# Spacing the loads of the last twelve experts' weights in a one-core transformer block with 32 experts

## The chip, the cores and the metric

The kernel runs on one core of one Trainium2 chip. The metric is the device time of one execution in microseconds (us), the median of several runs of the same kernel. Besides the timed runs there is one profiled execution, whose trace gives the start and the length of every instruction and the time from the issue of a DMA to its landing.

## The reference, cut to what matters

Four sequences of 512 tokens with 256 features pass through causal attention with 16 heads and then through a mixture of experts; the second half is what the change touches.

```
x = x + layernorm(attention(layernorm(x)))
h = layernorm(x);  n = w_norm * h * rsqrt(mean(h*h) + 1e-6)
p = softmax(n @ w_router);  w_topk, sel = top_k(p, 4)             # 32 experts, 4 for each token
buf[e] = the first 128 tokens that chose expert e
y[e] = (silu(buf[e] @ w_gate[e]) * (buf[e] @ w_up[e])) @ w_down[e]  # 256 -> 176 -> 256
out[token] += w_topk * y[e][slot]
out += sigmoid(n @ w_shared_gate) * shared_expert(n)
x = x + layernorm(h + out)
```

## The kernel before, in words

TensorE, VectorE, ScalarE, GpSimd and SyncE each run an instruction stream written out by hand, and semaphores join them. Attention goes batch by batch and fills the first 400 us or so. Meanwhile GpSimd scatters each token's normalized row into a DRAM table, slots_dram, with 128 rows for each expert.

Then come the 32 experts, one step each. For expert e:

- SyncE loads the 128 rows of the expert (`load_rows`, 136 KB, L396) into one of four row buffers. The tile is called OT in the trace, since it lies in that memory.
- TensorE transposes the rows of expert e+3 (`rows_transposed`, L845), multiplies those of e+2 by gate and up weights (`hidden`, L852), transposes the hidden activations of e+1 (L858) and multiplies those of e by the down weights (`outputs`, L866). These four pieces are one turn of its loop.
- VectorE scales the result by the routing weight into one of eight buffers (`weighted`, L1487; the buffers are the tiles act_sb and V, four each) and takes the token numbers and the weights out of the row buffer of expert e+2 (`meta`, L1473 and L1474).
- GpSimd adds the scaled rows into a DRAM accumulator by token number with an indirect DMA (`add`, L543).

There are three accumulators, acc0 to acc2. Up to expert 17 the adds take them in turn; from expert 18 on the even experts go to acc0 and the odd ones to acc1 (`ADDS`, with `BY_THREE` = 18). Rows of two experts may name the same token, so an add into an accumulator waits until the earlier add into it has landed. All adds go through GpSimd's one queue in the order of the experts.

The weights of an expert are two loads, gate and up (352 KB, L390) and down (192 KB, L393). `NW` = 20 experts have a place for them, and those are loaded before the step of expert 0. The weights of expert 20 + n go to the place of expert n, so they can be loaded once TensorE is through with expert n (`gu_full`, `d_full`).

SyncE's own loop over e, around L427, sets the order of all these loads. In each turn it waits until TensorE has transposed the rows of expert e and VectorE has done `meta(e)`, then issues the row load of expert e+4 into the same buffer. In turns 23 to 26 it also brings back a quarter of acc2 each (512 KB, L435, the tile probs), which has been complete since expert 17. In turns 2 to 13 it loads the weights of one expert each, 20 to 31 (L437 to L441). A load that SyncE issues goes into one queue behind all earlier ones of its own.

After the last adds SyncE loads acc0 and acc1 in quarters (L446, tile weights). TensorE sums all three accumulators in PSUM (L889), with 20 matmuls on zeros (L901) between acc2 and the other two, and VectorE and ScalarE do the last layernorm, batch by batch.

Of the kernel before, what the change touches and what calls it, by code (L numbers as in the profile page):

```python
# [13 lines left out]
E, TOPK, F, CAP = 32, 4, 176, 128  # L14
# [117 lines left out]
def landed(e):  # L132

    return (ADDS[ACC_OF[e]].index(e) + 1) * 16
# [23 lines left out]
def sandwich_kernel(nc, x, wqkv, wo, wn, wr, swgu, swd, wgu, wd, consts, out):  # L158
# [8 lines left out]
    with ExitStack() as ctx:  # L167
# [8 lines left out]
        def sem(name):  # L176
            return ctx.enter_context(nc.semaphore(name))
# [116 lines left out]
        NW = 20  # L294
# [34 lines left out]
        xt_full, xt_drained, gu_full, esil_ready = sem("xt_full"), sem("xt_drained"), sem("gu_full"), sem("esil_ready")  # L329
        act_ready, at_full, at_drained, d_full, y_ready = sem("act_ready"), sem("at_full"), sem("at_drained"), sem("d_full"), sem("y_ready")  # L330
# [33 lines left out]
        def _(sp):  # L364
# [24 lines left out]
            def load_gate_up(e):  # L389
                sp.dma_start(wgu_at[e % NW], wgu[e, :, :]).then_inc(wgu_loaded[e % NW], 16)  # L390

            def load_down(e):
                sp.dma_start(wd_at[e % NW], wd[e, :, :]).then_inc(wd_loaded[e % NW], 16)  # L393

            def load_rows(e, r):
                sp.dma_start(xe[:, r, :], slots_dram[e * CAP:e * CAP + CAP, :]).then_inc(xe_loaded[r], 16)  # L396
# [30 lines left out]
            for e in range(E):  # L427
                if e + NR < E:
                    sp.wait_ge(xt_full, e + 1)
                    sp.wait_ge(weight_ready, e + 1)  # L430
                    load_rows(e + NR, e % NR)
                if THIRD_AT <= e < THIRD_AT + B:
                    sp.wait_ge(acc_added[2], landed(BY_THREE - 1))
                    b = e - THIRD_AT
                    sp.dma_start(third[:, TB * b * H:TB * (b + 1) * H].rearrange("p (t f) -> p t f", f=H),  # L435
                                 acc_dram[2][0:T, :].rearrange("(t p) f -> p t f", p=P)[:, TB * b:TB * b + TB, :]).then_inc(third_loaded, 16)
                if e >= 2 and e - 2 + NW < E:  # L437
                    sp.wait_ge(gu_full, e - 1)
                    load_gate_up(e - 2 + NW)
                    sp.wait_ge(d_full, e - 1)  # L440
                    load_down(e - 2 + NW)  # L441


            def load_sum(i, b):
# [1126 lines left out]
```

## Time and profile before

| what | us |
|---|---|
| median of 3 timed runs | 552.98 |
| their lowest and highest | 551.78, 553.3 |
| the profiled execution, its own time | 555.98 |
| its span, from the first to the last instruction | 552.7 |
| busy in that span: TensorE matmul | 507.8 (92%) |
| VectorE | 352.1 (64%) |
| ScalarE | 264.8 (48%) |
| GpSimd | 193.0 (35%) |

Shares of busy time are means over the whole span. The change lies in the stretch of the experts, about 424 to 523 us of it, so the rows further down are nearly all from that stretch. PE is TensorE, PEld its weight load, DVE VectorE, ACT ScalarE, POOL GpSimd and SP SyncE; an engine's name with a q (SPq, POOLq) means its queue. Times in the rows are us from the start of the span. "x4" after a row means that four instructions stand in it.

### The profile page before, as it was taken

To read this page: it belongs to the slowest core of one execution; us is meant where nothing else is said; L and a number is where in the kernel's file an instruction comes from. 1 tells how busy PE (TensorE), PEld (TensorE's weight loads), DVE (VectorE), ACT (ScalarE), POOL (GpSimd) and SP (SyncE) were. 2 spreads that over 40 slices of the span, in tenths; PEclk is the share of its full clock that TensorE was granted. 3 is DMA by queue.
4 is the path that set the end of the run, shared out by engine and by line. 5 is a ranking of instruction groups with operands and counts; after the bars stand their busy time and mean duration, and the time that the engine had idled before them with its cause. 6 is when DMAs were issued, how large, how long until landed. Compare 5 with 4: busy or idle time off the path is not lost.

```text
span 552.7 us, 9151 instructions
## 1 busy us (share of the span) xinstructions
PE 507.8 (92%) x3047; PEld 368.0 (67%) x3047; DVE 352.1 (64%) x1076; ACT 264.8 (48%) x493; POOL 193.0 (35%) x281
## 2 busy tenths in 40 slices
PE   7998989899998999999899999999798999999982
PEld 3866657696666889666688966678476666777431
DVE  6597736778679677867966786758641344444137
ACT  2637752275783237578322756850520544444114
POOL 4202420211333721133372113356055355565412
PEclk8999999999999999999999999999999999999987
DMA  8991000000000210000011070096601699777674
GB/s 293 359 375 48 2 1 0 2 1 0 1 2 33 95 56 0 0 0 0 23 67 49 2 261 1 1 276 176 173 20 43 171 297 289 134 148 191 95 256 152
DMA packets 42980, 56.57 MB, mean 102 GB/s; under 512 B 4391, under 2 KB 33997, under 8 KB 42816
## 3 DMA queue, kind: packets, MB, share of 16 engines
q1 hardware_dynamic: 35264, 47.59, 27.3%
q0 software_dynamic: 7680, 8.53, 8.3%
q8 instruction: 19, 0.31, 0.2%
q14 instruction: 17, 0.14, 0.1%
HBM read 34.34 MB, written 26.35 MB: 110 GB/s over the span
## 4 chain that ended last, share of the span: by engine, by line
PE 45%; DVE 17%; DMA 11%; issue 5%; ACT 4%; DVEq 0%; POOL 0%; ACTq 0%; POOLq 0%; SPq 0%
PE ps L584 9%; PE ps L655 5%; PE ps L628 4%; PE ps L606 4%; DMA OT<-slots_dram 4%; DMA acc_dram<-V,tok 3%; PE ps L669 3%; PE ps L680 3%; PE ps L852 3%; DMA acc_dram<-act_sb,tok 3%; DVE stats L1162 2%; PE ps L781 2%; PE ps L708 2%; PE ps L866 2%; PE ps L713 1%
## 5 line engine op out<-in xcount | busy, mean ns | idle before, releaser
L1302 DVE TENSOR_REDUCE mx<-ps 128x4 f32<-128x1024 f32 (+2 forms) x96 | 95.1, 1040 | 21.9 <-PE ps L631 20.3
L508 POOL TENSOR_SCALAR_AFFINE_SELECT probs<-probs 128x256 f32<-128x256 f32 x128 | 50.7, 408 | 141.8 <-ACT probs L999 127.2
L486 POOL DMA_INDIRECT slots_dram<-xn,slot x64 | 63.1, 986 | 37.5 <-issue 37.5
L999 ACT ACTIVATE probs<-ps 128x896 f32<-128x896 f32 x64 | 57.5, 917 | 12.1 <-PE ps L655 10.4
L628 PE MATMUL ps<-KTe,QT 128*128 128x256 f32 (+3 forms) x128 | 44.5, 360 | 1.2 <-ACT KTo L973 1.0
L852 PE MATMUL ps<-weights,act_sb 128*128 128x352 f32 x128 | 43.3, 460 | 0.3 <-ACT act_sb L1087 0.3
L669 PE MATMUL ps<-probs,V 128*32 128x128 f32 (+3 forms) x512 | 38.6, 436 | 1.3 <-POOL probs L508 1.3
L628 PE MATMUL ps<-KTo,QT 128*128 128x256 f32 (+3 forms) x128 | 39.6, 321 | 0.0
L1087 ACT ACTIVATE act_sb<-ps,wn_sb 128x128 f32<-128x128 f32 x64 | 19.9, 364 | 37.2 <-PE ps L845 37.2
L655 PE MATMUL ps<-QT,KTe 128*128 128x512 f32 (+3 forms) x128 | 34.4, 350 | 2.8 <-ACT QT L1012 2.0
L584 PE MATMUL ps<-xnT_high,swgu_high 128*128 128x512 f32 x88 | 36.7, 417 | 0.2
L920 ACT ACTIVATE probs<-ps 128x512 f32<-128x512 f32 x20 | 12.0, 598 | 49.8 <-PE ps L584 49.8
L584 PE MATMUL ps<-xnT_low,swgu_high 128*128 128x512 f32 x88 | 34.8, 395 | 0.0
L584 PE MATMUL ps<-xnT_high,swgu_low 128*128 128x512 f32 x88 | 34.7, 395 | 0.0
L543 POOL DMA_INDIRECT acc_dram<-act_sb,tok x16 | 24.8, 1553 | 28.0 <-DVE act_sb L1487 25.9
L655 PE MATMUL ps<-QT,KTo 128*128 128x512 f32 (+3 forms) x128 | 34.0, 346 | 0.0
L1481 DVE TENSOR_TENSOR OT<-probs,ps 128x176 f32<-128x176 f32 x32 | 10.8, 338 | 35.7 <-ACT probs L1097 35.7
L1162 DVE BATCH_NORM_STATS2 stats<-ps 128x6 f32<-128x256 f32 x32 | 11.8, 421 | 31.9 <-PE ps L889 18.9
L543 POOL DMA_INDIRECT acc_dram<-V,tok x16 | 24.8, 1547 | 18.1 <-DVE V L1487 11.7
L606 PE MATMUL ps<-swd_sb,act_sb 128*128 128x256 f32 x128 | 31.0, 380 | 0.1
L574 PE MATMUL ps<-ident_b 128*128 128x512 bf16 x112 | 27.9, 380 | 3.2 <-DVE probs L1234 3.2
L631 PE MATMUL ps<-tri_b,ident_b 128*128 128x128 bf16 (+2 forms) x176 | 30.8, 249 | 0.0
(187 smaller groups left out, 1132.9 us busy)
## 6 DMA issues: line engine op xcount, KB each, us to landing
weights<-in_wgu SPq DMA_DIRECT2D x32, 352.0 KB, 6.0
slots_dram<-probs SPq DMA_DIRECT2D x1, 4352.0 KB, 20.6
acc_dram<-act_sb SPq DMA_DIRECT2D x2, 2176.0 KB, 21.3
OT<-slots_dram SPq DMA_DIRECT2D x32, 136.0 KB, 3.5
weights<-acc_dram SPq DMA_DIRECT2D x8, 512.0 KB, 8.4
weights<-in_wd SPq DMA_DIRECT2D x20, 192.0 KB, 6.3
probs<-in_wd SPq DMA_DIRECT2D x12, 192.0 KB, 5.2
acc_dram<-probs SPq DMA_DIRECT2D x4, 512.0 KB, 3.1
```

What stands on the lines that cost most here:

```text
L486: nc.gpsimd.indirect_dma_start(slots_dram, bass.IndirectOffsetOnAxis(ap=slot[:, t, k:k + 1].bitcast(u32), axis=0), xn[:, t, :], None, boun ...
L508: last = nc.gpsimd.affine_select(out=v, in_=v, compare_op=ALU.is_ge, fill=nothing, base=0, pattern=[[0, 2], [1, P]], channel_multiplier=-1)
L543: nc.gpsimd.indirect_dma_start(acc_dram[ACC_OF[e]], bass.IndirectOffsetOnAxis(ap=tok[:, e % NY:e % NY + 1], axis=0), y[e % NY], None, comp ...
L584: last = mm(z[:, n * S:n * S + S], swgu_sb[i][:, k, o:o + P], xnT[j][:, k, :], start=(k, i, j) == steps[0], stop=(k, i, j) == steps[-1])
L606: last = mm(ps_of(ph, "down")[:, t * H:t * H + H], act[c][:, t * P:t * P + P], swd_sb[:, c, :], start=c == 0, stop=c == SC - 1)
L628: mm(z[:, n * stride:n * stride + keys], QT[:, 2 * c + hh // 2, t * P:t * P + P], KT[hh % 2][:, 2 * c + hh // 2, 0:keys], start=n % both = ...
L631: last = mm(diagonal[:, first:first + both, :], ident_b[:, :], tri_b[:, None, :].to_broadcast([P, both, P]), start=False, stop=True)
L655: last = mm(z[:, o:o + w], kt[:, kb * P:kb * P + P], qt[:, kb * P:S], start=True, stop=True)
L669: last = mm(z[32 * j:32 * j + 32, kb * P:S], V[:, kb, (4 * c + j) * (HD + 1):(4 * c + j) * (HD + 1) + 2 * HD], p, start=kb == 0, stop=kb = ...
L852: last = mm(bank(1, r % 2)[:, 0:2 * F], xeT[:, r % 2, k, :], wgu_sb[e % NW][:, k, :], start=k == 0, stop=k == KH - 1)
L999: o = go(pA[c % 2][:, heads[0], :], z[:, 0:896], ACT.Exp)
L1302: v.tensor_reduce(mx[:, t, 4 * c + heads[0]:4 * c + heads[0] + n], z, AX, ALU.max).then_inc(drained[ph.slot("max", c, i)], 1)
```

## The change

In place of one expert's weights in each of the turns 2 to 13, SyncE loads one expert's weights in each even turn from 2 to 24. The weights of expert 20 + n go out in turn 2n + 2. The waits ahead of them, the places they go to and the semaphores they count up are the same, and so are the number and the sizes of the loads.

```diff
-                if e >= 2 and e - 2 + NW < E:
-                    sp.wait_ge(gu_full, e - 1)
-                    load_gate_up(e - 2 + NW)
-                    sp.wait_ge(d_full, e - 1)
-                    load_down(e - 2 + NW)
+
+                n = e // 2 - 1
+                if e % 2 == 0 and 0 <= n < E - NW:
+                    sp.wait_ge(gu_full, n + 1)
+                    load_gate_up(n + NW)
+                    sp.wait_ge(d_full, n + 1)
+                    load_down(n + NW)
```

## Rows read from the trace of the kernel before

**Rows 1.** The chain that ended last, first half of the experts: start, us, what.
```profile
437.87 4.72 DMA OT<-slots_dram
...
446.13 4.76 DMA OT<-slots_dram
```

**Rows 2.** The same chain, second half of the experts and what follows them.
```profile
485.30 4.87 DMA acc_dram<-act_sb,tok
...
490.93 4.40 DMA acc_dram<-V,tok
...
496.08 5.04 DMA acc_dram<-V,tok
...
518.67 3.82 DMA acc_dram<-V,tok
...
528.99 3.69 PE ps L889 x4
```

**Rows 3.** Timeline of TensorE, the down matmuls of experts 3, 17 and 18.
```profile
441.01 1.03 PE L866 MATMUL ps<-weights,act_sb 96*128 96x256 f32 x4
...
480.46 1.03 PE L866 MATMUL ps<-probs,act_sb 96*128 96x256 f32 x4
...
482.95 1.03 PE L866 MATMUL ps<-probs,act_sb 96*128 96x256 f32 x4
```

**Rows 4.** Stretches: PE, PEld, DVE, ACT, POOL busy (count), PE clock, DMA share, GB/s.
```profile
442.00:474.00 32.00, 29.79 (x135) 19.63 (x135) 13.39 (x62) 13.47 (x44) 17.48 (x12) 1.00 1.08 281
474.00:485.00 11.00, 11.00 (x54) 8.12 (x53) 5.43 (x26) 5.52 (x18) 6.19 (x4) 1.00 0.62 102
...
492.00:504.00 12.00, 12.00 (x60) 8.90 (x59) 5.71 (x28) 5.83 (x20) 6.66 (x5) 1.00 1.01 268
...
525.00:532.00 7.00, 4.96 (x8) 2.04 (x9) 0.00 (x0) 0.00 (x0) 0.00 (x0) 0.80 0.96 312
```

**Rows 5.** DMA issues from 437 to 470 us: count, KB each, median us to landing.
```profile
weights<-in_wgu SPq DMA_DIRECT2D x11, 352.0 KB, 6.0
...
OT<-slots_dram SPq DMA_DIRECT2D x12, 136.0 KB, 5.0
...
acc_dram<-act_sb,tok POOLq DMA_INDIRECT x8, 6.9
```

**Rows 6.** DMA issues from 474 to 489 us.
```profile
OT<-slots_dram SPq DMA_DIRECT2D x6, 136.0 KB, 2.7
acc_dram<-act_sb,tok POOLq DMA_INDIRECT x4, 3.8
```

**Rows 7.** DMA issues from 490 to 503 us.
```profile
acc_dram<-V,tok POOLq DMA_INDIRECT x4, 5.1
acc_dram<-act_sb,tok POOLq DMA_INDIRECT x1, 4.3
```

**Rows 8.** Timeline of SyncE and GpSimd, first and last weight loads, first add.
```profile
435.75 0.32 SPq L396 DMA_DIRECT2D OT<-slots_dram  x1
435.98 1.57 POOL L543 DMA_INDIRECT acc_dram<-act_sb,tok  x1 [11.44 <-DVE act_sb L1487]
436.12 0.42 SPq L390 DMA_DIRECT2D weights<-in_wgu  x1
...
466.75 0.46 SPq L393 DMA_DIRECT2D probs<-in_wd  x1
```

**Rows 9.** DMA issues from 436 to 436.3 us, and from 469 to 470 us.
```profile
acc_dram<-act_sb,tok POOLq DMA_INDIRECT x1, 6.3
...
acc_dram<-V,tok POOLq DMA_INDIRECT x1, 5.0
```

**Rows 10.** Timeline of VectorE, SyncE and TensorE: last scaled result, turn 24, expert 31.
```profile
513.14 0.48 DVE L1487 TENSOR_SCALAR V<-ps,wslot 128x256 f32<-128x256 f32 x1 [0.38 <-PE ps L866]
...
494.73 0.32 SPq L396 DMA_DIRECT2D OT<-slots_dram  x1
...
508.72 1.35 PE L852 MATMUL ps<-weights,act_sb 128*128 128x352 f32 x4
```

## The prediction

> **What bounds the kernel now.** I read first the chain of work that ended last, then the timelines of TensorE and GpSimd, then the stretches with their DMA share, and last the landing times of the DMAs. The chain shows that the experts have two limits, one after the other.
>
> In the first half the chain runs through row loads [rows 1]: TensorE stands until the rows of an expert land. The reader is to see how long one turn of that ring is. The row load issued at 437.87 lands 4.72 us later, and the row load that hangs on it three steps further goes out at 446.13. That is 8.26 us, of which 8.26 - 4.72 = 3.54 us are TensorE, VectorE and the issue. Where nothing is waited for, a step takes 2.49 us (expert 17 to 18: 482.95 - 480.46 [rows 3]), so three take 7.47, and a row load is free as long as it lands within 7.47 - 3.54 = 3.93 us. Beside the weight loads it takes 5.0 us in the median of twelve [rows 5]; after them 2.7 us [rows 6]. From expert 3 to expert 18 the fifteen steps take 482.95 - 441.01 = 41.94 us, where 15 x 2.49 = 37.35 would do. So **4.6 us** are lost [rows 3]. This is what the weight loads cost today.
>
> In the second half the chain runs through the adds into DRAM [rows 2]. From expert 18 on two accumulators take turns, so every second add waits for the one before the last to land. Add 18 lands after 4.87 us and the next one into its accumulator starts at 490.93, 0.76 us behind the landing. Two steps are 4.98 us, so an add that lands within 4.98 - 0.76 = 4.22 us costs nothing. Alone it takes 3.8 us [rows 6]; beside the four loads of acc2 it takes 4.3 to 5.1 [rows 7], and the adds fall behind. Add 31 starts at 518.67 [rows 2], though its rows were ready at 513.14 + 0.48 = 513.62 [rows 10]. So a step saved before add 18 is worth its full length at the end only if the chain from add 18's start to add 31's landing, 518.67 + 3.82 - 485.30 = 37.19 us [rows 2], stays as long as it is.
>
> The DMA share says how much room there is. It is 1.08 over the stretch of the weight loads, 0.62 behind it, and 1.01 beside the loads of acc2 [rows 4]. A row load and an add thus cost 0.62 x 2.49 = 1.5 us of DMA time a step. A step beside the weights takes (3.54 + 5.0) / 3 = 2.85 us [rows 1, 5] and so 1.08 x 2.85 = 3.1 us of DMA time, which leaves 1.6 us for one expert's weights.
>
> **The change, part by part.** No instruction is added or removed: the same 24 loads leave SyncE's queue, with the same waits. Those waits are on TensorE's work for expert n in turn 2n + 2, n + 2 turns old or older, so they are passed at once and hold up no row load behind them. Issuing costs SyncE 0.42 us a load [rows 8] as before; SyncE has most of a step to spare, which hides it. GpSimd's queue issues the same adds; only what it meets in the DMA engines is other.
>
> *Term 1, the first half.* Over two steps the DMA now has 2 x 1.5 + 1.6 = 4.6 us of work in 4.98 us: a share of 0.93, no longer over 1. But the row load of an odd turn still stands behind the weights of the turn before. The trace has exactly one such case with nothing queued ahead: row load at 435.75, weights at 436.12 [rows 8], next row load at 437.87, landing at 442.59 [rows 1]. It lands 6.84 us behind the even row's issue. That first stall stays: with a bound of 3.93 it is 4.72 - 3.93 = 0.79 us. Later the odd row goes out a full step after the even one, so it takes 6.84 - 2.49 = 4.35 us and stalls TensorE by 4.35 - 3.93 = 0.42 us. A stalled step lengthens the ring of the next odd row as well, so that one is free; the stalls come every fourth step, at 8, 12 and 16 ahead of add 18. I take 0.79 + 3 x 0.42 = 2.05 us lost in place of 4.6: a **gain of 2.5 us** at add 18. Ends: no stall after the first (3.8 gained), or every such row at the measured 4.72 (0.79 four times, 1.4 gained).
>
> *Term 2, the chain of adds.* Four weight pairs, of turns 18 to 24, now fall into the second half; turns 20, 22 and 24 are issued about when adds 18, 20 and 22 go out, all of them into acc0, and the last two also meet the loads of acc2, where the share was already 1.01 [rows 4]. An add issued with one weight pair on a quiet queue is add 0, at 435.98: 6.3 us [rows 8, 9]. One issued some 3 us behind the last load of weights, at 466.75 [rows 8], is add 12, 5.0 us [rows 9]. Under a full queue they take 6.9 [rows 5]. So add 18 goes from 4.87 to 6.3, +1.4. Add 20 then comes 1.4 us later against its weights and goes from 4.40 to 5.0, +0.6. Add 22, later still, from 5.04 to the 5.1 of the loads of acc2, +0.1. The odd adds trail one step behind the even ones and are held by GpSimd's order. Sum: **2.1 us longer**. Ends: all adds as beside acc2's loads today, 0; add 18 and 20 at 6.3 and 22 at the 6.9 of the full queue, 5.2 (+1.4, +1.9, +1.9).
>
> *What is covered.* In turns 24 to 27 the row loads stand behind acc2's quarters and the last weights, and TensorE may lose 1 us or two there. That is covered: the last add starts 5 us after its rows are ready [rows 2, 10]. If the adds did not lag, it would count in full. The weights of expert 31 leave with turn 24, whose row load is at 494.73, and TensorE's last matmuls with gate and up weights start at 508.72 [rows 10]: 14 us for a load that lands after 6.0 us beside the others [rows 5].
>
> *The tail.* From the last landing to the end of the span 552.7 - 522.5 = 30.2 us pass, and the change leaves its instructions alone. The granted clock is 0.80 over 525 to 532 [rows 4], that is, at the lower level of 1.2 GHz for part of it, after TensorE had waited for the first quarters of acc0 and acc1. Four summing matmuls take 3.69 us there [rows 2]. Where that falls may move with the adds. At the higher level they would take about half, so I bound it at 1.8 us either way and take 0.
>
> **Sum:** -2.5 + 2.1 = -0.4 us against the profiled execution's 555.98 us (span 552.7, 3.3 us around it). That execution stands 3.0 us above the median; the same difference from the median gives 552.98 - 0.4 = **552.6 us**. About 0.3%, 1.66 us, is what a measurement of this kernel can tell from no change, so this is a forecast of none.
>
> **The rivals.**
>
> *Faster: the adds hardly notice.* For it: four loads of 512 KB in four steps raise an add only to 4.3 to 5.1 us [rows 7], and a weight pair of 544 KB every second step is half that traffic. Against it: add 0 met a single pair and took 6.3 [rows 9]. If adds 18, 20 and 22 land in 4.9, 4.8 and 5.1 us, the chain grows by 0.4 us, and if the odd rows land within 3.93 us, 3.8 us are gained: -3.4, **549.6 us**. The Trainium skill, page "DMA: Bandwidth & Descriptors", section "Queues, rings and completion order", speaks for this one: each DMA engine goes round the queues packet by packet, so an add waits for one packet of the loads at a time and not for all of them. By that rule the 6.3 and 6.9 us of the trace would be too long, so the trace bears it out only in part, and it gets no more than the chance below.
>
> *Slower: the adds meet the weights where only two accumulators are left.* Place: GpSimd's adds 18 to 24. For it: up to expert 17 three accumulators allow 3 x 2.49 - 0.76 = 6.71 us a landing, from 18 on 4.22, and the window with acc2's loads, full at 1.01, gets two more pairs of 1.6 us in five steps. Against it: a late add lies further behind its weights, so the delay limits itself. Price: the 5.2 us of the upper end, less the 2.5 of term 1: +2.7, **555.7 us**. It decides from the point where the landings of adds 18, 20 and 22 grow by over 2.5 + 1.66 = 4.2 us together.
>
> *It does nothing of the sort:* the weights of a late expert come too late for TensorE. For it there is only that turn 24 also brings a quarter of acc2; against it stands the margin of 14 - 6.0 = 8 us, the smallest of the twelve. The load would have to take over twice its present time; I put it at +2 us, 555 us.
>
> **How the numbers follow.** The forecast of no change, with its own range of 551.0 to 554.4 us, gets 0.46; the faster case 0.31; the slower one 0.19 and the late weights 0.04, together 0.23. The range reaches to near the two outer cases, 549.7 to 555.3 us, with one in ten left out on each side.
>
> **What would show it.** Step one is right if the steps from expert 3 to 18 take 38.4 to 40.6 us and the waits of L845 for rows fall to a few. Step two is right if the chain still runs through the adds from 18 on, with add 18 at 5.5 us or more to landing, and if 18's start to 31's landing takes 38 to 41 us. The prediction is wrong if that stretch stays at 37 us or less (then faster), if it goes over 42 (then slower), if the DMA share from 442 to 474 stays over 1, or if a wait of L852 for weights appears.

## The result, and the profile after

| | before | after |
|---|---|---|
| median, us | 552.98 | 555.56 |
| lowest and highest of 5 runs, us | 551.54, 553.30 | 554.81, 557.91 |
| the profiled execution, its own time, us | 555.98 | 554.81 |
| its span, us | 552.7 | 553.1 |

The ratio after to before is 1.0061, with a 95% interval of 1.0040 to 1.0082: the change makes the kernel slower by 2.6 us, over the 0.3% that can be told from no change. It lies 0.3 us above the forecast range, and beside the 555.7 us of the rival "the adds meet the weights where only two accumulators are left".

One caution first. The two profiled executions differ by only 0.4 us, and the profile of the changed kernel even has the lower time of its own. The kernel before was profiled in one of its longest executions: its last add starts 34.0 us ahead of the end (552.7 - 518.67 [rows 2]), against 31.7 us after the change (553.1 - 521.36, below), with the same instructions in that tail. So the stretch of the experts is compared on its own, and repeats of both kernels are among the experiments.

The stretches first, in the columns of [rows 4].

```profile
442.00:474.00 32.00, 31.89 (x154) 23.11 (x153) 14.84 (x68) 15.27 (x50) 19.87 (x13) 1.00 0.99 213
474.00:485.00 11.00, 11.00 (x53) 7.91 (x52) 5.67 (x27) 5.51 (x18) 6.44 (x5) 1.00 0.96 213
...
492.00:504.00 12.00, 9.02 (x42) 5.87 (x41) 3.89 (x19) 4.00 (x15) 3.56 (x3) 1.00 1.08 289
525.00:532.00 7.00, 4.71 (x10) 1.77 (x8) 0.00 (x0) 0.00 (x0) 0.00 (x0) 0.76 0.92 269
```

The reader is to see that the stretch with a full DMA share has changed its place. The DMA share of 442 to 474 fell from 1.08 to 0.99, and TensorE's busy time there rose from 29.79 to 31.89 us. The quiet stretch behind it is gone: 474 to 485 went from 0.62 to 0.96. From 492 to 504 the share rose from 1.01 to 1.08, TensorE's busy time fell from 12.00 to 9.02 us, and three GpSimd instructions stand where there were five.

TensorE's timeline: the down matmuls of experts 3, 18 and 28, and the three transposes that stood longest for their rows (in brackets the idle time and what ended it).

```profile
442.26 1.03 PE L868 MATMUL ps<-weights,act_sb 96*128 96x256 f32 x4
...
480.41 1.03 PE L868 MATMUL ps<-probs,act_sb 96*128 96x256 f32 x4
...
494.65 0.44 PE L847 MATMUL ps<-cst,OT 128*128 128x128 f32 x2 [0.75 <-DMA OT<-slots_dram]
...
498.31 0.44 PE L847 MATMUL ps<-cst,OT 128*128 128x128 f32 x2 [0.95 <-DMA OT<-slots_dram]
...
502.29 0.44 PE L847 MATMUL ps<-cst,OT 128*128 128x128 f32 x2 [1.27 <-DMA OT<-slots_dram]
...
509.03 1.03 PE L868 MATMUL ps<-weights,act_sb 96*128 96x256 f32 x4
```

Expert 3 to 18 now takes 480.41 - 442.26 = 38.15 us, 3.8 less than the 41.94 of [rows 3]. Expert 18 to 28 takes 509.03 - 480.41 = 28.6 us, where ten steps of 2.49 would take 24.9: 3.7 us of the gain are given back on TensorE alone, by waits for rows that stand nowhere in this stretch of the first profile of before.

GpSimd's adds: 18, 20, 22, 24 and 31.

```profile
482.77 1.55 POOL L545 DMA_INDIRECT acc_dram<-act_sb,tok  x1 [0.92 <-DVE act_sb L1489]
...
489.07 1.55 POOL L545 DMA_INDIRECT acc_dram<-V,tok  x1 [2.26 <-DMA acc_dram<-act_sb,tok]
...
496.98 1.55 POOL L545 DMA_INDIRECT acc_dram<-V,tok  x1 [4.52 <-DMA acc_dram<-V,tok]
...
504.95 1.55 POOL L545 DMA_INDIRECT acc_dram<-act_sb,tok  x1 [4.56 <-DMA acc_dram<-V,tok]
...
521.36 1.55 POOL L545 DMA_INDIRECT acc_dram<-V,tok  x1 [0.30 <-issue]
```

Add 18 starts 2.5 us earlier than before (482.77 against 485.30 [rows 2]), and add 31 starts 2.7 us later (521.36 against 518.67). From start to start that is 38.6 us in place of 33.4. The step from add 18 to add 20 takes 6.3 us, and the next two take 7.9 and 8.0, where 4.98 would be free. In the kernel before these three steps took 5.6, 5.2 and 5.8, so they are 5.6 us longer; from add 24 to add 31 it is 16.4 us in place of 16.8. The whole lengthening of 5.2 us thus lies in the landings of adds 18, 20 and 22. Landing times stand in the DMA issues, first of 438 to 482 us, then of 482 to 489, then of 489 to 499 (count, KB each, median us to landing).

```profile
weights<-in_wgu SPq DMA_DIRECT2D x8, 352.0 KB, 4.7
OT<-slots_dram SPq DMA_DIRECT2D x17, 136.0 KB, 3.7
...
acc_dram<-act_sb,tok POOLq DMA_INDIRECT x2, 4.9
...
probs<-acc_dram SPq DMA_DIRECT2D x4, 512.0 KB, 7.9
OT<-slots_dram SPq DMA_DIRECT2D x4, 136.0 KB, 6.4
weights<-in_wgu SPq DMA_DIRECT2D x1, 352.0 KB, 8.2
...
acc_dram<-V,tok POOLq DMA_INDIRECT x4, 7.2
```

In the first half a row load lands after 3.7 us, within the 3.93 that are free; beside the packed weights it was 5.0 [rows 5]. Adds 18 and 19 take 5.5 and 4.2 us (median 4.9). Then come the four quarters of acc2 and the last weights, and adds 20 to 23 take 7.2 us, 2.1 more than with the quarters alone [rows 7]; the row loads take 6.4. SyncE's timeline shows how they meet: a quarter of acc2 in each of two turns, and the weights of expert 31 right behind the second. The weights of expert 30 have gone out at 487.60, ahead of the first.

```profile
490.08 0.43 SPq L435 DMA_DIRECT2D probs<-acc_dram  x1
...
492.57 0.43 SPq L435 DMA_DIRECT2D probs<-acc_dram  x1
493.05 1.18 SPq L390 DMA_DIRECT2D weights<-in_wgu  x1
494.27 0.43 SPq L393 DMA_DIRECT2D probs<-in_wd  x1
```

The chain that ended last, from the meeting to the tail:

```profile
489.71 4.89 DMA OT<-slots_dram
494.79 7.45 DMA OT<-slots_dram
...
510.30 4.53 DMA acc_dram<-act_sb,tok x2
514.83 8.44 DMA acc_dram<-V,tok x3
523.29 4.42 DMA weights<-acc_dram
527.75 5.26 PE ps L891 x8
```

The row load of 494.79, issued right behind the last weights, lands after 7.45 us. As listed, the chain runs from 489.71 to 502.24 through row loads and TensorE and enters the adds only at add 26, by way of a scaled result of VectorE. The releasers in such a chain are inferred, and the timeline of VectorE and GpSimd shows that this one did not hold add 26:

```profile
505.03 0.48 DVE L1489 TENSOR_SCALAR act_sb<-ps,wslot 128x256 f32<-128x256 f32 x1 [0.40 <-PE ps L868]
...
510.09 0.48 DVE L1489 TENSOR_SCALAR V<-ps,wslot 128x256 f32<-128x256 f32 x1 [0.40 <-PE ps L868]
510.30 1.56 POOL L545 DMA_INDIRECT acc_dram<-act_sb,tok  x1 [1.95 <-DMA acc_dram<-act_sb,tok]
```

The first row scales the result of expert 26, which is ready at 505.51. The second, which the chain names, is that of expert 28 and still runs when add 26 starts at 510.30. Add 26 starts 1.57 us behind the landing of add 24 (504.95 + 3.78 = 508.73), just as in the kernel before (501.88 + 4.26 = 506.14, start at 507.71), and 4.8 us after its own rows were ready. From add 22 on every add starts 3.9 us or more after its rows are ready, and the last one 6.6 us, where it was 5.0 before. In the two repeats below (experiments 1 and 12) the chain runs through the adds all the way. So the adds alone set the end, and what TensorE loses behind expert 18 is covered by them.

### The profile page after: what moved, and what is told of

It reads as the page before. It is cut to its first block, busy times and chain, and to the rows that moved or that the text cites. A ratio compares the mean times of both kernels' runs of the same rounds, so it can differ in the third digit from the quotient of the medians.

```text
span 553.1 us, 9151 instructions
## 1 busy us (share of the span) xinstructions
PE 507.6 (92%) x3047; PEld 369.4 (67%) x3047; DVE 352.1 (64%) x1076; ACT 264.5 (48%) x493; POOL 192.9 (35%) x281
## 4 chain that ended last, share of the span: by engine, by line
PE 51%; DVE 16%; DMA 6%; issue 4%; ACT 4%; DVEq 0%; ACTq 0%; SPq 0%
PE ps L586 9%; PE ps L854 5%; PE ps L657 5%; PE ps L630 4%; PE ps L608 4%; PE ps L868 4%; PE ps L671 3%; PE ps L682 3%; DMA OT<-slots_dram 3%; DVE stats L1164 2%; PE ps L783 2%; PE ps L710 2%; DMA acc_dram<-V,tok 2%; PE ps L576 1%; PE ps L715 1%
## 5 line engine op out<-in xcount | busy, mean ns | idle before, releaser
L854 PE MATMUL ps<-weights,act_sb 128*128 128x352 f32 x128 | 43.2, 460 | 0.3 <-ACT act_sb L1089 0.3
L671 PE MATMUL ps<-probs,V 128*32 128x128 f32 (+3 forms) x512 | 38.6, 436 | 1.3 <-POOL probs L510 1.3
L1089 ACT ACTIVATE act_sb<-ps,wn_sb 128x128 f32<-128x128 f32 x64 | 19.9, 363 | 37.2 <-PE ps L847 37.2
L657 PE MATMUL ps<-QT,KTe 128*128 128x512 f32 (+3 forms) x128 | 34.5, 350 | 2.8 <-ACT QT L1014 2.0
L586 PE MATMUL ps<-xnT_low,swgu_high 128*128 128x512 f32 x88 | 35.3, 402 | 0.0
L586 PE MATMUL ps<-xnT_high,swgu_low 128*128 128x512 f32 x88 | 35.2, 400 | 0.0
L1483 DVE TENSOR_TENSOR OT<-probs,ps 128x176 f32<-128x176 f32 x32 | 10.8, 338 | 35.3 <-ACT probs L1099 35.3
L633 PE MATMUL ps<-tri_b,ident_b 128*128 128x128 bf16 (+2 forms) x176 | 30.8, 249 | 0.0
```

The lines of the kernel that those rows point to most:

```text
L586: last = mm(z[:, n * S:n * S + S], swgu_sb[i][:, k, o:o + P], xnT[j][:, k, :], start=(k, i, j) == steps[0], stop=(k, i, j) == steps[-1])
L657: last = mm(z[:, o:o + w], kt[:, kb * P:kb * P + P], qt[:, kb * P:S], start=True, stop=True)
L671: last = mm(z[32 * j:32 * j + 32, kb * P:S], V[:, kb, (4 * c + j) * (HD + 1):(4 * c + j) * (HD + 1) + 2 * HD], p, start=kb == 0, stop=kb = ...
L854: last = mm(bank(1, r % 2)[:, 0:2 * F], xeT[:, r % 2, k, :], wgu_sb[e % NW][:, k, :], start=k == 0, stop=k == KH - 1)
```

## The experiments

Two theories stood. **M (meeting):** the loss comes where the last weight pairs meet acc2's loads, in a stretch that those loads already fill (a share of 1.01 [rows 4]). **W:** two accumulators beside weight pairs are enough for the loss, with or without acc2's loads. All kernels do the whole computation. Each ratio is to the kernel before, run beside it. "18 to 31" is from the start of add 18 to the start of add 31, and "0 to 31" from the start of add 0, both in the profiled execution.

| kernel | median, us | ratio (95%) | expert 3 to 18 | 18 to 31 | 0 to 31 |
|---|---|---|---|---|---|
| before, first profile | 552.98 | | 41.94 | 33.4 | 82.7 |
| changed, first profile | 555.56 | 1.0061 (1.0040 to 1.0082) | 38.15 | 38.6 | 84.1 |
| 1 changed again | 555.87 | 1.0052 (1.0033 to 1.0071) | 38.11 | 38.3 | 83.8 |
| 2 changed, acc2 late | 553.17 | 1.0011 (0.9992 to 1.0030) | 38.53 | 37.2 | 83.1 |
| 3 before, acc2 late | 554.07 | 1.0024 (1.0003 to 1.0045) | 41.01 | 35.3 | 83.7 |
| 4 changed, three accumulators longer | 552.61 | 0.9992 (0.9973 to 1.0011) | 38.71 | 35.8 | 81.9 |
| 5 before again, one run | 551.71 | | 40.53 | 34.7 | 82.6 |
| 6 changed, late six packed | 552.26 | 0.9981 (0.9961 to 1.0001) | 39.69 | 35.2 | 82.3 |
| 7 before, acc2 spaced | 552.28 | 0.9977 (0.9958 to 0.9996) | 40.86 | 34.6 | 82.8 |
| 8 = 6 with acc2 spaced | 551.83 | 0.9977 (0.9955 to 0.9999) | 40.37 | 34.3 | 82.1 |
| 9 early packed, late spaced | 556.30 | 1.0054 (1.0035 to 1.0073) | 41.78 | 38.6 | 87.7 |
| 10 before, three accumulators longer | 554.11 | 1.0026 (1.0010 to 1.0042) | 41.21 | 34.9 | 83.5 |
| 11 = 6, three accumulators a little longer | 552.73 | 0.9995 (0.9973 to 1.0018) | 39.43 | 35.1 | 82.2 |
| 12 changed, third look, one run | 554.47 | | 38.67 | 38.8 | 84.9 |

**1. The changed kernel again**, with no edit.

> The changed kernel once more, for how far its profile repeats. Both theories: the steps from expert 3 to 18 take 38.2 us again and the stretch from add 18's start to add 31's landing 41 to 44 us. What stands before the experts (add 0 began 1.25 us later in the changed kernel's profile) and the tail behind the last landing (27.9 us there, 30.2 before) has nothing to do with the change and should move from run to run by 1 or 2 us.

The time repeated: 555.87 us. So did both halves: 38.11 us from expert 3 to 18, and adds 20 to 23 at 6.6 to 7.1 us. Its chain that ended last:

```profile
489.74 13.35 DMA acc_dram<-V,tok x3
503.09 9.91 DMA acc_dram<-act_sb,tok x4
...
528.86 2.00 PE ps L891 x4
```

Here the adds hold the end, three of them in 13.35 us from 489.74 on. The first four summing matmuls take 2.00 us, where [rows 2] have 3.69 for the same four: the tail differs from one execution to the next, whatever the kernel.

**2. The changed kernel with acc2's loads behind the last rows.** The weight pairs stay where the change put them; acc2 no longer meets them.

```diff
-THIRD_AT = 23
+THIRD_AT = 28
```

> The changed kernel with the four loads of acc2 moved from turns 23 to 26 to turns 28 to 31. Theory M (adds 20 to 23 lose because the last weight pairs meet acc2's loads): their landing falls from 7.2 to 5.5 us or less, the stretch from add 18's start to add 31's landing from 42.4 to 37 to 39 us, the row loads of turns 23 to 27 land in under 4.3 us, and the time is 2 to 5 us under the changed kernel's. Theory W (two accumulators beside weight pairs are enough for the loss): adds 18 to 23 keep 5.5 us and more at every step, the stretch stays at 41 us or more, and the time is within 1.5 us of the changed kernel's.

The time fell by 2.7 us, to that of the kernel before, as M has it. The stretch from add 18 missed M's range all the same: 37.15 us to add 31's start and 41.0 to its landing. Its DMA issues of 490 to 500 us and of 500 to 508.5 us say why.

```profile
OT<-slots_dram SPq DMA_DIRECT2D x4, 136.0 KB, 2.7
weights<-in_wgu SPq DMA_DIRECT2D x1, 352.0 KB, 4.3
...
acc_dram<-V,tok POOLq DMA_INDIRECT x4, 4.2
...
probs<-acc_dram SPq DMA_DIRECT2D x4, 512.0 KB, 7.6
...
acc_dram<-act_sb,tok POOLq DMA_INDIRECT x3, 5.8
```

Without the meeting, rows land after 2.7 us in place of 6.4 and adds after 4.2 in place of 7.2, beside the same last weight pair. But from turn 28 on SyncE has no row load to pace it, so the four quarters leave back to back, from 501.69 us on, and adds 24 to 26 take 5.8, 7.6 and 5.0 us. The meeting was not taken away whole, it was moved. W holds for add 18 alone: it took 6.8 us, with no load of acc2 near, and adds 20 to 23 came back to 3.9 to 4.6.

**3. The kernel before with the same edit.**

> The kernel before with the same move of acc2's loads. Theory M and W alike: adds 20 to 24 land in 3.8 us in place of 4.3 to 5.2, the stretch from add 18's start to add 31's landing falls from 37.2 to 35.5 to 36.5 us; the loss of 4.6 us between experts 3 and 18 stays. Time 0.5 to 2 us under the kernel before, unless the four loads land after TensorE wants them at about 513 us, in which case the same.

A miss: by its ratio it became 1.3 us slower, which is at the edge of what can be told. Adds 20 to 24 landed after 3.8 to 4.1 us, as expected, and then the bunch of quarters cost more than was saved. DMA issues of 501 to 508 us:

```profile
probs<-acc_dram SPq DMA_DIRECT2D x4, 512.0 KB, 7.3
...
acc_dram<-act_sb,tok POOLq DMA_INDIRECT x3, 7.3
```

Adds 25 and 26, beside four quarters in a bunch, take 7.6 and 7.3 us (the third in the row is add 24); beside one quarter a step it was 4.3 to 5.1 [rows 7]. So moving acc2 seems to be a cost in itself, and experiment 2 understates what the meeting is worth. Experiments 1 to 3 were run beside the same executions of the kernel before, with a median of 552.67 us. With acc2's loads in their old place, spacing the weights costs 3.2 us (555.87); with the loads late in both kernels it gains 0.9 (553.17 against 554.07), which by itself is not clear of the noise. The difference, 4.1 us, is what hangs on acc2's loads.

**4. As 2, with three accumulators up to expert 23.** This takes away what W needs.

```diff
-BY_THREE = 18
-THIRD_AT = 23
+BY_THREE = 24
+THIRD_AT = 28
```

> The changed kernel with three accumulators up to expert 23 in place of 17, and acc2's loads in turns 28 to 31. An add may now take 6.71 us to land for nothing up to expert 23. Theory M: with the meeting gone anyway, this is worth at most 1.5 us more than moving acc2's loads alone. Theory W: the whole loss of the second half goes, add 23 starts within 1 us of its scaled rows, and the time is 4 to 6 us under the changed kernel's, 2 us or more under that of the kernel with only acc2's loads moved.

Up to 23 no add waited for one before it, with the weight pairs beside them, and yet the time is only 0.6 us under that of experiment 2, which is within the noise; from add 0 to add 31 the profiles differ by 1.2 us. Two accumulators beside weight pairs alone are worth no more than that, so W is a small part at most. How much of the meeting's cost needs the two accumulators, no run here separates.

**5. The kernel before again.**

> The kernel before once more, for how far its profile repeats. Both theories: experts 3 to 18 take 41 to 42 us, add 18's start to add 31's start 33 to 34 us (33.4 in the first profile). The start of add 0 and the time from add 31's start to the end of the span move by 1 to 2.5 us on their own account (436.0 and 34.1 us in the first profile; 435.6 to 437.3 and 31.5 to 34.3 in the five others).

Expert 3 to 18 took 40.53 us and add 18 to 31 34.7, both a little outside what was expected. The time from add 0 to add 31 repeated within 0.1 us (82.6), and the tail took 30.8 us in place of 34.0. So what the packed weights cost in the first half varies between executions (3.2 to 4.6 us over 37.35), and the second half makes up for it.

**6. The last six pairs packed again**, into turns 14 to 19, the first six spaced as the change has them.

```diff
-                n = e // 2 - 1
-                if e % 2 == 0 and 0 <= n < E - NW:
+                turns = [2, 4, 6, 8, 10, 12, 14, 16, 18]
+                turns += [15, 17, 19]
+                turns.sort()
+                n = turns.index(e) if e in turns else -1
+                if n >= 0:
```

> The changed kernel with its weight loads in turns 2, 4, 6, 8, 10, 12, 14 and then 15, 16, 17, 18, 19, so that none is left where acc2's loads begin, and only two from turn 18 on. Theory M: adds 20 to 23 land in 4.3 to 5.2 us as in the kernel before, the row loads of turns 23 to 27 in under 4 us, add 18's start to add 31's start takes 33 to 35 us in place of 38.4, experts 3 to 18 take 38.5 to 40 us, and the time is 1 to 3 us under that of the kernel before. Theory W: adds 18 to 21 meet the packed pairs with two accumulators and pile up, the stretch takes 36 us or more, and the time is that of the kernel before or more.

3.3 us under the changed kernel: packing the last pairs again undoes the loss. M had it 1 to 3 us under the kernel before and 33 to 35 us from add 18 to add 31; 0.8 and 35.2 are just outside. Its stretches:

```profile
474.00:485.00 11.00, 9.58 (x43) 6.28 (x43) 4.45 (x21) 4.29 (x14) 5.67 (x5) 1.00 1.10 288
...
492.00:504.00 12.00, 11.51 (x56) 8.16 (x55) 5.75 (x27) 5.55 (x19) 6.23 (x5) 1.00 0.97 243
```

The full stretch, 1.10, now lies from 474 to 485, and 492 to 504 is down to 0.97 with TensorE at 11.51 us. Expert 3 to 18 lost 1.5 us of the gain, and the adds got 3.4 back.

**7. The kernel before with acc2's loads one behind every second turn** (21, 23, 25 and 27): the other half of the meeting thinned out, the weights untouched.

```diff
-THIRD_AT = 23
+THIRD_AT = 21
...
-                if THIRD_AT <= e < THIRD_AT + B:
+                if THIRD_AT <= e < THIRD_AT + 2 * B and (e - THIRD_AT) % 2 == 0:
...
-                    b = e - THIRD_AT
+                    b = (e - THIRD_AT) // 2
```

> The kernel before with acc2's four loads in turns 21, 23, 25 and 27 in place of 23 to 26. Both theories: a 512 KB load every second step leaves a DMA share of (2 x 1.5 + 1.5) / 4.98 = 0.9, adds 18 to 27 land in 3.8 to 4.8 us, add 18's start to add 31's start falls from 33.4 to 31.5 to 33 us, and the time is 0 to 2 us under the kernel before's.

The time was as expected, 0.8 us faster; the stretch from add 18 was not (34.6 us, against 33.4 and 34.7 in the two profiles of before). The gain is at the edge of what can be told, and the profile does not show where it comes from.

**8. Experiments 6 and 7 together.**

> The two edits together: weights in turns 2 to 14 by twos and then 15 to 19, acc2's loads in turns 21, 23, 25 and 27. Theory M: both gains add up, 2 to 5 us under the kernel before. Theory W: adds 18 to 23 stay over 5 us and the time is within 1 us of the kernel before's.

551.83 us, the fastest of all and 1.2 us (0.2%) under the kernel before; M had expected it faster. Adds 18 to 31 took 34.3 us, against 34.7 in the second profile of the kernel before. So with both sides of the meeting thinned out, little more is to be had than the two halves give by themselves.

**9. The first six pairs packed, the last six spaced**: the reverse of 6.

```diff
-                n = e // 2 - 1
-                if e % 2 == 0 and 0 <= n < E - NW:
+                turns = [2, 3, 4, 5, 6, 7, 14, 16, 18, 20, 22, 24]
+                n = turns.index(e) if e in turns else -1
+                if n >= 0:
```

> The part of the change that lies in the second half, alone: weights in turns 2 to 7 one after the other as in the kernel before, then in turns 14, 16, 18, 20, 22 and 24 as in the changed one. If the loss comes from the pairs of turns 18 to 24, add 18's start to add 31's start takes 36.5 to 39 us as in the changed kernel, adds 20 to 23 land in 6.5 us or more, experts 3 to 18 take 38.5 to 40.5 us, and the time is 1.5 to 4 us over the kernel before's. If the loss has another place, the time is within 1 us of the kernel before's.

The ratio is that of the change, and 18 to 31 again takes 38.6 us: the late pairs alone carry the loss. DMA issues of 491 to 502 us:

```profile
probs<-acc_dram SPq DMA_DIRECT2D x4, 512.0 KB, 7.9
OT<-slots_dram SPq DMA_DIRECT2D x4, 136.0 KB, 7.0
weights<-in_wgu SPq DMA_DIRECT2D x1, 352.0 KB, 8.6
...
acc_dram<-V,tok POOLq DMA_INDIRECT x4, 7.1
```

These are the values of the changed kernel. Expert 3 to 18 missed its range: six packed pairs cost 41.78 us, as much as twelve did. That should have made it some 3 us slower than the changed kernel; the time shows 0.4 to 0.7. Its profiled execution was the longest of its six runs, and the rest of that gap stays open.

**10. The kernel before with three accumulators up to 23 and acc2 late**: the partner of 4, with packed weights.

> The kernel before with three accumulators up to expert 23 and acc2's loads in turns 28 to 31, beside the changed kernel with the same edits (552.61 us, ratio 0.9992). Theory M: without the meeting the spacing by itself is worth its first half, so this one is 1 to 3 us slower than that. Theory W: the spacing costs as soon as adds count, and with accumulators enough it costs nothing and gains the same 1 to 3 us; a time equal within 0.8 us would say that the adds hide the first half's gain whatever the accumulators.

554.11 us, 1.5 us behind experiment 4 (1.9 by the ratios). With the meeting gone in both, spacing the weights is worth what its first half gives. Both theories had it so, so this run does not decide between them.

**11. Experiment 6 with three accumulators up to expert 20**, and acc2's loads one turn later.

```diff
-BY_THREE = 18
-THIRD_AT = 23
+BY_THREE = 21
+THIRD_AT = 24
```

> Weights in turns 2 to 14 by twos and then 15 to 19, three accumulators up to expert 20, acc2's loads in turns 24 to 27. Adds 18 to 20 have 6.71 us to land while the last weights go by, and from add 21 on only acc2's loads stand beside them: add 18's start to add 31's start takes 32.5 to 34.5 us, and the time is 1 to 4 us under the kernel before's. At 35 us or more the loads of acc2 alone make the adds pile up.

35.1 us from add 18 to add 31, not under 34.5, and no change in time. Three experts more on three accumulators give nothing here: acc2's loads alone still make the adds behind expert 21 pile up.

**12. The changed kernel, a third look.**

> The changed kernel a third time, one profile. Add 0's start to add 31's start takes 83.5 to 84.5 us (84.1 and 83.8 in its other two profiles, 82.7 and 82.6 in two of the kernel before). From add 31's start to the end of the span: 31.7 and 31.5 us in its two profiles, 34.1 and 30.8 in those of the kernel before; if it is 33 us or more, this stretch moves by itself and carries part of the spread of the times.

The stretches repeated, 84.9 us from add 0 to add 31 being a little over the expected, and the tail took 31.7 us, so it did not move. The chain runs through the adds from add 18 on. The two profiles of before have 82.7 and 82.6 us from add 0 to add 31, the three of the changed kernel 84.1, 83.8 and 84.9.

## Why the prediction was wrong

- **What bounds the kernel** held: row loads in the first half, adds in the second, and the limits of 3.93 and 4.22 us. With row loads at 3.7 us, TensorE's weight loads for the transposes had five waits for rows left ahead of expert 18, 1.7 us in all, and the fifteen steps took 0.8 us more than 37.35.
- **Term 1** was right in its mechanism and its sign, not in its list of stalls: the first one of 0.79 us did not come (the row load of turn 3, issued at 439.12, landed after 3.6 us), and 0.8 us were lost in all where 2.05 were forecast. The gain is 3.8 us between the first two profiles; over all profiles add 18 starts 45.7 us behind add 0 (mean of three) in place of 48.6 (mean of two), 2.9 us, where 2.5 was forecast with ends of 1.4 and 3.8. The mean is under 3.8 because the packed weights cost 3.2 to 4.6 us, and not 4.6 each time (experiment 5).
- **Term 2 is the step that failed**, by its size. It was put at 2.1 us, between ends of 0 and 5.2. It measured 38.6 - 33.4 = 5.2 us in the first two profiles and 38.6 - 34.1 = 4.5 on the means. Add 18 was nearly right: 5.5 to 6.0 us in the three profiles, with 6.3 forecast. Adds 20 and 22 were not: 5.0 and 5.1 forecast, 7.2 measured. The argument was that a late add lies further behind its weights, so that the delay limits itself. Experiment 2 bears this out where no other large load is near (adds 20 and 22, issued 2.2 and 1.2 us behind their weights, land after 3.9 and 4.6 us), and the changed kernel shows it false beside acc2's loads: add 22 is issued 3.9 us behind its weights (496.98 and 493.05) and takes 7.2. The prediction had the row that spoke against it, a share of 1.01 in the very stretch [rows 4]. The 6.9 us of the earlier full queue [rows 5] was the right row for adds 20 to 23; it stood at the upper end only, and there for add 22 alone.
- **The cover** held, though it was mis-sized. TensorE's waits were put at 1 to 2 us behind an add that lags by 5; from expert 18 to 28 they came to 3.7 us. But the adds fell further behind as well, 3.9 to 7.1 us from add 22 on, so the end does not feel TensorE's waits: the 5.2 us are the adds' own. An estimate from the smallest of these lags, less the 0.8 us that an add takes when nothing holds it (add 18): a chain of adds up to some 3 us shorter would have come back in full.
- **The slower rival** had place and price: 555.7 us, with 555.56 measured. What was wrong was its chance of 0.19. That it fits to 0.1 us is in part luck: its two parts were 5.2 and 2.5, where the means of the profiles have 4.5 and 2.9, which makes 1.6 us and not the 2.6 measured. By its own sign, a stretch from add 18's start to add 31's landing of over 42 us, it came: 521.36 + 3.8 - 482.77 = 42.4.
- **The faster rival** fell: the adds 20 to 23 land after 7.2 us, not 4.8 to 5.1. (Its three landings add up to 0.5 us, not 0.4; nothing hangs on that.) The rule of the Trainium skill behind it (page "DMA: Bandwidth & Descriptors", section "Queues, rings and completion order") makes an add wait for one packet of the loads at a time; the trace does not show what each engine served when, so it refutes the estimate made from that rule, not the rule.
- **Late weights** did not happen: the gate and up weights of expert 31 landed after about 8.2 us, and the gate and up matmuls (L854) show no wait for them.
- **The tail** was taken as unchanged. It is, in its instructions, but it spans 30.8 to 34.0 us in the two profiles of the kernel before, 31.5 to 31.7 in the three of the changed one. With only one profile of before, that spread hid the loss between the two profiles.

**What stays open.** The profiles show +1.6 us between add 0 and add 31 (84.3 against 82.7 on the means); the timed runs are 2.6 to 3.2 us apart. The three profiled spans of the changed kernel (553.1, 550.9, 552.7) lie on the mean 1.3 us under the median span of its 17 timed executions, 553.5. So the missing 1 us or so may be in executions that were not looked at; where in them, no run here shows. The shortest of the 17, 550.9, is a profiled one. The granted clock explains little of it: its mean is 0.986 over these 17 and 0.989 over the 35 executions of the kernel before beside experiment 1, and among those 35 the thirteen under 0.9875 have a median span only 1.0 us longer than the others.

## What to carry to other kernels

Loads that are spread out do not vanish: before moving traffic out of a full stretch, compare, for the stretch it goes to, the DMA share and the slack of each transfer there (here 4.22 us a landing in place of 6.71, at a share already of 1.01). Price every transfer in a stretch whose share is at 1 by the durations of a full queue, also those that come late. Ask whether a path that covers another's waits is itself lengthened by the change; and check a step of the chain against the time at which the data of each instruction was ready, before you believe that the other path holds the end. And hold a profile pair against repeats before reading a sub-percent difference from it.

## What the runs showed of the hardware that was not expected

- Four loads of 512 KB issued back to back raised the two adds beside them to 7.6 and 7.3 us (experiment 3), one load in each step only to 4.3 to 5.1 [rows 7], with the same bytes.
- Beside one weight pair every second step and no other large load, add 18 took 6.8 us and adds 20 to 23 came back to 3.9 to 4.6 by themselves (experiment 2). Its timelines have add 18 0.2 us behind the issue of a pair (483.21 and 483.05), add 20 2.2 us behind (490.78 and 488.55) and add 22 1.2 us behind (495.41 and 494.23).
- The same four summing matmuls took 3.69 us in one execution [rows 2] and 2.00 in another (experiment 1): the granted clock was at its lower level, 1.2 GHz, for part of the stretch of the first (0.80 [rows 4], and 0.76 after the change) and 1.00 in the second. In both TensorE had just waited for the first quarters of the accumulators. The end need not move with it: the tail of the changed kernel is 31.7 us in the profile with 0.76 and 31.5 in the one with 1.00.
- Add 26 starts 1.56 or 1.57 us behind the landing of add 24 in both kernels and in their repeats, where the other adds that wait for a landing start about 0.75 us behind it. No run here shows why.
